# Local attention in a stack of eight stages: the small matmuls cut into halves, other TensorE work put between them

## The chip, the cores and the metric

The kernel runs on 1 core of one Trainium2 chip. The metric is device time in microseconds (us) of one execution. A core has five engines that run side by side and meet only at semaphores: TensorE (PE; its weight loads are listed apart as PEld), VectorE (DVE), ScalarE (ACT), GpSimd (POOL) and SyncE (SP), which issues the DMAs. TensorE writes to PSUM, which has eight banks.

## The reference

The program is a stack of eight residual blocks on 2 x 1024 tokens of 128 channels, x = x + f(layernorm(x)). The second and the fourth block, both called stage B here, are the same network: six layers, each a windowed attention followed by a gated feed-forward. One layer's attention, cut to what matters:

```
x: 2 x 1024 x 128; 16 heads of 64; window w = 32
q, k, v = split(shift_tokens(x) @ Wqkv)
q, k = l2norm per head, times a scale, then rotary with a scale that falls with distance
for each window of 32 queries: keys and values are the 32 of the window before and its own 32
sim = 8 * q k^T, masked outside 32 back;  attn = softmax(sim);  out = attn v
x = x + out @ Wo
x = x + (a * gelu(gate)) @ W2 + b2,   a, gate = split(layernorm(shift(x)) @ W1 + b1)
```

All of it is in float32.

## The kernel before

Stage B keeps the stream b_y in SBUF with channels on partitions. A layer's attention is done in 16 tiles of 128 tokens, its feed-forward in 4 groups of 512 tokens. The unit of the program is the slot. In slot i every engine works for several tiles at once: x = tile i+2 is projected and rotated, y = tile i+1 gets its transposed queries and keys, its scores and its softmax weights, z = tile i is multiplied with its values and scaled, done = tile i-1 goes through the output projection. Beside this each slot does one quarter of a feed-forward group: the kinds A, B, C, D of slots, by i modulo 4. Slots -2 to 5 stand written out, then a loop of five turns has 16 slots each, then 16 more are written out; a stage has 96 slots with a tile z, the program 192.

Nothing schedules the slots at run time or at build time: tensor_slot, scalar_slot, vector_slot, pool_slot and sync_slot each write one engine's instructions of a slot in a fixed order, with waits on semaphores (need). An engine works in that order, so a wait holds up everything behind it on the same engine.

TensorE's order in a slot before: query projection (q, L691), output projection of done (wo, L708), one feed-forward piece (L713, L717 or L722), key and value projection (k, v, L691), transposes of y's queries and keys (tq, tk, L737), value matmuls (pv, L751), score matmuls (s, L762), the second feed-forward piece (f, L773, L777 or L787), transposes of z's output (ot, L793). A value step is 16 heads times two blocks of 32 keys times four windows, each a 32 x 32 by 32 x 64 matmul; a score step is 8 head pairs times four windows times two heads. A float32 matmul is two matmuls and two weight loads in the trace; a transpose is one of each.

PSUM is used in pairs of banks. PAIR_USERS lists the ten users of a slot in turn; take_pair makes a user wait until the user four places earlier in that ring has been read (bank_read says by whom).

The other engines' steps that matter:

- ScalarE: copies and squares of the projected queries and keys (b_raw L818, b_sq L820), copy of the values (L826), copies of the transposed queries and keys (b_qt L829, b_kt L833, L836), Ln and Exp for the norms (L841, L843), the copy of the transposed output (b_o L860), the exponentials of the scores in two halves (b_p L865), and in one slot of four the GELUs (L877).
- VectorE: for x the products with the cosine (L927), sums of squares (L929), rotation sums (L977), the norm on the queries (L1014); for z the sums of the softmax weights (L943), their 32 x 32 transposes into b_pt (L947), the reciprocal (L950), the scaling of the results into b_ot (L986); for y mask and scale of the scores (L995) and their maxima (L1000).
- GpSimd: the products with the sine (L647), the norm on the keys (L653), the subtraction of the maxima (L657).
- SP: the values of the 32 tokens before each window are a copy of b_v shifted by 32 partitions (b_vp, L567 and L568), the next tile's input b_xs, the feed-forward's input f_x, and weights.

The helper previous_values names the semaphore on which b_vp lands. hold and need (L309) are the waits on TensorE, GpSimd and SP.

## Time and profile before

| | us |
|---|---|
| median of 3 runs | 9143.89 (9137.95 to 9152.38) |
| the profiled execution | 9146.17 |
| its span, first to last instruction | 9144.4 |
| TensorE matmuls busy | 7073.0 (77%) |
| VectorE busy | 4975.5 (54%) |
| ScalarE busy | 3093.1 (34%) |
| GpSimd busy | 2473.9 (27%) |

The page first lists these sums over the whole span, then the busy tenths of 40 slices and the TensorE clock granted in each. It then lists the groups of instructions: their count, the busy time of the group, the mean length of one, and how long the engine stood idle just before them with the engine that ended the wait; "issue" there means that the profile shows nothing that it waited for. The eight stages follow one another, so a share of the whole span says little about stage B: its own stretches are cut out with the view by windows, and the timeline of a slot shows who waits for whom.

### The profile page before, as it was taken

How to read it: one execution, taken by the hardware profiler on the slowest of the kernel's cores; microseconds unless marked ns; L12 is line 12 of the kernel's file. 1: busy time of each engine (PE TensorE's matmuls, PEld its weight loads, DVE VectorE, ACT ScalarE, POOL GpSimd, SP SyncE). 2: the span in 40 equal slices, each digit the busy share in tenths (PEclk: the TensorE clock that was granted, in tenths of full speed). 3: DMA queues.
4: the chain of work that ended last, by engine and by line, in shares of the span. 5: the costliest groups of instructions: out<-in, count | busy, mean ns of one | idle time of the engine just before them, and what ended most of it. 6: DMA issues, size and time to landing. Idle time of an engine off the chain costs nothing.

```text
span 9144.4 us, 237166 instructions
## 1 busy us (share of the span) xinstructions
PE 7073.0 (77%) x99744; PEld 4450.4 (49%) x99744; DVE 4975.5 (54%) x6512; ACT 3093.1 (34%) x4640; POOL 2473.9 (27%) x1738
## 2 busy tenths in 40 slices
PE   7877787777787657878778888677677688888886
PEld 2245555555554215555555555455554344444444
DVE  7866676766665437666666666422222144434441
ACT  7744444444443104444444444200000122232221
POOL 0044454444443225444444444200000000000000
PEclk8889999998998779999999999765556677777777
DMA  0011111111111001111111111000000100000001
GB/s 14 1 42 37 33 39 31 39 36 34 35 36 34 0 18 31 39 31 37 32 40 35 34 38 33 16 0 0 0 0 10 41 1 0 0 0 0 0 10 41
DMA packets 85205, 205.43 MB, mean 22 GB/s; under 512 B 17424, under 2 KB 42256, under 8 KB 81936
## 3 DMA queue, kind: packets, MB, share of 16 engines
q1 hardware_dynamic: 84240, 191.50, 7.0%
q8 instruction: 736, 12.06, 0.6%
q14 instruction: 229, 1.88, 0.1%
HBM read 64.56 MB, written 1.05 MB: 7 GB/s over the span
## 4 chain that ended last, share of the span: by engine, by line
PE 41%; issue 8%; DVE 8%; ACT 2%; POOL 1%; DMA 1%; DVEq 0%; ACTq 0%; POOLq 0%; SPq 0%
PE ps L751 4%; PE ps L1418 3%; PE ps L691 3%; PE ps L1702 3%; PE ps L1732 3%; PE ps L762 2%; PE ps L1751 2%; PE ps L737 1%; PE ps L2091 1%; PE ps L2121 1%; PE ps L1368 1%; DVE g_rec L1513 1%; PE ps L787 1%; PE ps L793 1%; PE ps L1445 1%
## 5 line engine op out<-in xcount | busy, mean ns | idle before, releaser
L647 POOL TENSOR_TENSOR b_sp<-b_raw,b_tab 128x512 f32<-128x512 f32 x768 | 1252.4, 1652 | 696.1 <-ACT b_raw L818 618.7
L691 PE MATMUL ps<-b_wqkv,b_xs 128*128 128x512 f32 x2304 | 1129.5, 629 | 46.9 <-ACT f_ge L877 26.6
L751 PE MATMUL ps<-b_v,b_pt 32*32 32x64 f32 x24576 | 802.9, 222 | 202.7 <-issue 202.6
L751 PE MATMUL ps<-b_vp,b_pt 32*32 32x64 f32 x24576 | 801.2, 223 | 193.4 <-issue 191.5
L927 DVE TENSOR_TENSOR b_a<-b_raw,b_tab 128x1024 f32<-128x1024 f32 x384 | 511.3, 1332 | 570.0 <-ACT b_raw L818 569.0
L657 POOL TENSOR_TENSOR b_p<-b_p,b_st 128x512 f32<-128x512 f32 x384 | 497.3, 1295 | 1160.1 <-DVE b_st L1000 1160.1
L751 PEld LDWEIGHTS ps<-b_v,b_pt 32*32 32x32 f32 x24576 | 653.7, 110 | 256.8 <-issue 256.8
L751 PEld LDWEIGHTS ps<-b_vp,b_pt 32*32 32x32 f32 x24576 | 640.7, 110 | 217.5 <-issue 214.3
L691 PEld LDWEIGHTS ps<-b_wqkv,b_xs 128*128 128x128 f32 x2304 | 447.1, 204 | 556.9 <-issue 552.0
L1794 ACT ACTIVATE g_pr<-ps 128x512 f32<-128x512 f32 x704 | 366.1, 601 | 841.6 <-PE ps L1732 778.7
L762 PE MATMUL ps<-b_kt,b_qt 64*32 64x64 f32 x24576 | 348.3, 234 | 375.5 <-issue 368.2
L1047 POOL COPY g_ws<-g_w 128x384 f32 x16 | 8.1, 509 | 2286.4 <-DVE resid L1532 2284.9
L860 ACT COPY b_o<-ps 128x1024 f32<-128x1024 f32 x192 | 194.6, 1013 | 1166.4 <-PE ps L793 1166.4
L818 ACT COPY b_raw<-ps 128x1024 f32<-128x1024 f32 x384 | 387.6, 1010 | 430.0 <-PE ps L691 406.2
L995 DVE SCALAR_TENSOR_TENSOR b_p<-ps,b_band 128x512 f32<-128x512 f32 x384 | 263.6, 686 | 488.9 <-PE ps L762 488.9
L1513 DVE RECIPROCAL g_rec<-ps 128x1024 f32<-128x1024 f32 x32 | 209.8, 6558 | 572.2 <-PE ps L1494 572.2
L737 PE MATMUL ps<-squares,b_a 128*128 128x128 f32 x3072 | 403.1, 277 | 143.3 <-DVE b_y L953 98.0
L653 POOL TENSOR_TENSOR b_a<-b_a,b_inv 128x1024 f32<-128x1024 f32 x192 | 366.9, 1911 | 528.4 <-DVE b_a L977 525.9
L986 DVE TENSOR_TENSOR b_ot<-ps,b_st 128x512 f32<-128x512 f32 x384 | 247.4, 686 | 478.5 <-PE ps L751 478.1
L977 DVE TENSOR_TENSOR b_a<-b_a,b_sp 128x1024 f32<-128x1024 f32 x384 | 504.6, 1354 | 0.0
L762 PEld LDWEIGHTS ps<-b_kt,b_qt 64*32 64x32 f32 x24576 | 284.9, 109 | 431.2 <-issue 423.9
L737 PEld LDWEIGHTS ps<-squares,b_a 128*128 128x128 f32 x3072 | 349.9, 142 | 279.1 <-issue 232.5
(316 smaller groups left out, 13482.6 us busy)
## 6 DMA issues: line engine op xcount, KB each, us to landing
b_vp<-b_v SPq DMA_DIRECT2D x192, 384.0 KB, 3.5
b_vp<-b_v SPq DMA_DIRECT2D x192, 128.0 KB, 3.5
m_w<-in_wexp SPq DMA_DIRECT2D x32, 578.0 KB, 4.4
b_wqkv<-in_watt SPq DMA_DIRECT2D x12, 1536.0 KB, 7.8
b_xs<-b_y SPq DMA_DIRECT2D x384, 32.0 KB, 1.9
f_x<-b_y SPq DMA_DIRECT2D x96, 128.0 KB
b_wf<-in_wffn SPq DMA_DIRECT2D x12, 537.5 KB, 4.6
b_wo<-in_watt SPq DMA_DIRECT2D x12, 512.0 KB, 4.5
```

Of the source, the lines that this page charges most:

```text
L647: m = nc.gpsimd.tensor_tensor(out[:, :, c, :], raw[:, :, 1 - c, :], sin, ALU.mult)
L653: nc.gpsimd.tensor_tensor(keys, keys, wide(k.b.inv[:, 16:32], LD), ALU.mult).then_inc(s.t_sin, 1)
L657: nc.gpsimd.tensor_tensor(pr, pr, wide(k.b.st[:, 8 * h:8 * h + 8], 64), ALU.subtract).then_inc(s.t_sub, 1)
L691: m = nc.tensor.matmul(bank(k, at[name] + n), xs[:, :], k.b.wqkv[:, INNER * part + 512 * n:INNER * part + 512 * n + 512], start=True, stop ...
L737: m = nc.tensor.transpose(k.ps[:, BANK * to + 128 * a8:BANK * to + 128 * a8 + 128], qk[:, INNER * i + 128 * a8:INNER * i + 128 * a8 + 128] ...
L751: m = nc.tensor.matmul(k.ps[rows, BANK * t.pv + 64 * head:BANK * t.pv + 64 * head + 64], pt[rows, r, a8 % 4, c, :], v[rows, 64 * head:64 * ...
L762: m = nc.tensor.matmul(k.ps[32 * j:32 * j + 32, BANK * (t.s + r) + 64 * a8:BANK * (t.s + r) + 64 * a8 + 64], k.b.qt[64 * r:64 * r + 64, 12 ...
L818: nc.scalar.copy(k.b.raw[:, half], bank(k, at, 2)).then_inc(s.t_copy, 1)
L927: nc.vector.tensor_tensor(out, src, cos, ALU.mult).then_inc(s.t_cos, 1)
L977: nc.vector.tensor_tensor(av[:, half], av[:, half], k.b.sp[:, half], ALU.add).then_inc(s.t_rot, 1)
L1513: nc.vector.reciprocal(k.g.rec[:, :], bank(k, first, 2)).then_inc(s.g_norm, 1)
L1794: nc.scalar.activation(k.g.pr[n % 8][:, :], bank(k, n % GH), ACT.Exp).then_inc(s.g_exp, 1)
```

## The change

TensorE's order in a slot becomes: q, wo, the first feed-forward piece, k, the first eight heads of pv, v, the last eight heads of pv, tq, tk, f, the first half of s, ot, the second half of s. The first half of pv waits for the first half of the transposed weights (t_pt), the second for the second, and each half raises t_pv. PAIR_USERS is brought into the new order, so f takes the pair of pv, wo the pair of the f before, k the pair of the s before, s the pair of v.

VectorE does the transposes into b_pt ahead of the sums; its two scalings of the results stand ahead of one rotation sum each; the norm on the queries and the feed-forward's pieces of the kinds B and D stand ahead of the masks and maxima. ScalarE does Ln and Exp ahead of the copies of transposed queries and keys. SP waits for the slot's query projection (t_proj) before it copies the shifted values.

```diff
-PAIR_USERS = ("q", "wo", "k", "v", "tq", "tk", "pv", "s", "f", "ot")
+PAIR_USERS = ("q", "wo", "k", "pv", "v", "tq", "tk", "f", "s", "ot")
...
         need(sp, k, s.t_copy, t.y.n * 7 + 5)
-        need(sp, k, s.t_pv, t.y.n - 1)
+        need(sp, k, s.t_pv, t.y.n * 2 - 2)
+        if t.x is not None:
+            need(sp, k, s.t_proj, t.x.n * 3 + 1)
...
     if x is not None:
         project("k", 1)
-        project("v", 2)
+    for h in range(2):
+        if z is not None:
+            if h == 0:
+                take_pair(pe, k, t, "pv")
+                need(pe, k, *previous_values(k, z))
+            need(pe, k, s.t_pt, z.n * 2 + h + 1)
+            pt = k.b.pt[:, 512 * h:512 * h + 512].rearrange("p (r a c q) -> p r a c q", r=2, a=4, c=2)
+            for head in range(8 * h, 8 * h + 8):
...
+            m.then_inc(s.t_pv, 1)
+        if h == 0 and x is not None:
+            project("v", 2)
...
-    if z is not None:
-        take_pair(pe, k, t, "pv")
-        need(pe, k, s.t_pt, (z.n + 1) * 2)
-        need(pe, k, *previous_values(k, z))
-        for head in range(2 * PAIRS):
...
+    for h in range(2):
+        if y is not None:
+            if h == 0:
+                take_pair(pe, k, t, "s")
+                need(pe, k, s.t_heads, y.n * 5 + 3)
+            kt = k.b.kt[y.at % 2]
+            for a8 in range(4 * h, 4 * h + 4):
...
+            if h == 1:
+                m.then_inc(s.t_turn, 1)
+        if h == 0 and z is not None:
+            take_pair(pe, k, t, "ot")
+            need(pe, k, s.t_scaled, z.n * 2 + 2)
...
+        need(dve, k, s.t_pv, z.n * 2)
         for h in range(2):
             half = slice(512 * h, 512 * h + 512)
+            need(dve, k, s.t_heads, z.n * 5 + (h + 4))
             nc.vector.transpose(k.b.pt[:, half], k.b.p[:, half]).then_inc(s.t_pt, 1)
+        need(dve, k, s.t_rec, z.n * 3)
+        for h, pr in enumerate(halves(k.b.p)):
+            nc.vector.tensor_reduce(k.b.st[:, 16 + 8 * h:24 + 8 * h], pr, AX.X, ALU.add).then_inc(s.t_rec, 1)
...
+    for i in range(2):
+        if z is not None:
+            need(dve, k, s.t_pv, z.n * 2 + i + 1)
...
+            nc.vector.tensor_tensor(out, pv, rec, ALU.mult).then_inc(s.t_scaled, 1)
+        if x is not None:
+            av = k.b.a[x.at % 2]
...
```

TensorE's order in the written-out slot 5 (kind B), before:

```order
L691 MATMUL ps<-b_wqkv,b_xs 128x512 x2
L708 MATMUL ps<-b_o,b_wo 128x128 x8
L691 MATMUL ps<-b_wqkv,b_xs 128x512 x4
L737 MATMUL ps<-squares,b_a 128x128 x16
L751 MATMUL ps<-b_vp,b_pt 32x64 x4
L751 MATMUL ps<-b_v,b_pt 32x64 x4
...
L762 MATMUL ps<-b_kt,b_qt 32x64 x64
L777 MATMUL ps<-squares,f_sq 128x1 x4
L793 MATMUL ps<-squares,b_ot 128x128 x8
```

The two rows of value matmuls alternate sixteen times each. The same slot of the changed kernel, where each half has eight of either row:

```order
L693 MATMUL ps<-b_wqkv,b_xs 128x512 x2
L741 MATMUL ps<-b_vp,b_pt 32x64 x4
L741 MATMUL ps<-b_v,b_pt 32x64 x4
...
L693 MATMUL ps<-b_wqkv,b_xs 128x512 x2
L741 MATMUL ps<-b_vp,b_pt 32x64 x4
L741 MATMUL ps<-b_v,b_pt 32x64 x4
...
L756 MATMUL ps<-squares,b_a 128x128 x16
L769 MATMUL ps<-squares,f_sq 128x1 x4
L790 MATMUL ps<-b_kt,b_qt 32x64 x32
L800 MATMUL ps<-squares,b_ot 128x128 x8
L790 MATMUL ps<-b_kt,b_qt 32x64 x32
```

The key projection stands ahead of the first half, the value projection between the halves, the second feed-forward piece (f_sq) now ahead of the scores, and the output transposes between the two halves of the scores.

VectorE's order in the same slot, before, from the sums of z's weights to the norm on x's queries:

```order
L943 TENSOR_REDUCE b_st<-b_p 128x8 x2
L947 STREAM_TRANSPOSE b_pt<-b_p 128x512 x2
L950 RECIPROCAL b_st<-b_st 128x16
...
L970 TENSOR_TENSOR b_ss<-b_ss,b_tiny 128x32
L977 TENSOR_TENSOR b_a<-b_a,b_sp 128x1024 x2
L986 TENSOR_TENSOR b_ot<-ps,b_st 128x512 x2
L995 SCALAR_TENSOR_TENSOR b_p<-ps,b_band 128x512
L1000 TENSOR_REDUCE b_st<-b_p 128x8
L995 SCALAR_TENSOR_TENSOR b_p<-ps,b_band 128x512
L1000 TENSOR_REDUCE b_st<-b_p 128x8
L1004 TENSOR_TENSOR f_x<-squares,b_fsd 128x512
L1014 TENSOR_TENSOR b_a<-b_a,b_inv 128x1024
```

and now:

```order
L950 STREAM_TRANSPOSE b_pt<-b_p 128x512 x2
L953 TENSOR_REDUCE b_st<-b_p 128x8 x2
L956 RECIPROCAL b_st<-b_st 128x16
...
L976 TENSOR_TENSOR b_ss<-b_ss,b_tiny 128x32
L987 TENSOR_TENSOR b_ot<-ps,b_st 128x512
L993 TENSOR_TENSOR b_a<-b_a,b_sp 128x1024
L987 TENSOR_TENSOR b_ot<-ps,b_st 128x512
L993 TENSOR_TENSOR b_a<-b_a,b_sp 128x1024
L1001 TENSOR_TENSOR b_a<-b_a,b_inv 128x1024
L1004 TENSOR_TENSOR f_x<-squares,b_fsd 128x512
L1015 SCALAR_TENSOR_TENSOR b_p<-ps,b_band 128x512
L1020 TENSOR_REDUCE b_st<-b_p 128x8
```

The scalings (b_ot) moved ahead of the rotation sums, one each, and masks and maxima (b_band, then b_st) to the slot's end, behind the norm on the queries.

## Rows read from the trace of the kernel before

**Rows 1.** Line 943 in each of the two stages: its first and last start, us.

```profile
L943 DVE TENSOR_REDUCE b_st<-b_p x192: 670/676/686, 537.4 to 2889.0; 128x8 f32<-128x512 f32 x192
L943 DVE TENSOR_REDUCE b_st<-b_p x192: 669/676/686, 3461.6 to 5805.2; 128x8 f32<-128x512 f32 x192
```

**Rows 2.** Windows: us, busy PE, PEld, DVE, ACT, POOL, granted clock, DMA share, GB/s.

```profile
537.30:2888.40 2351.10, 1869.13 (x42065) 1319.18 (x42065) 1580.35 (x2035) 1017.37 (x1432) 1106.43 (x723) 0.92 0.12 34
...
3461.50:5804.60 2343.10, 1872.16 (x42063) 1325.30 (x42062) 1581.99 (x2035) 1015.29 (x1432) 1102.76 (x723) 0.92 0.12 35
5804.60:9144.40 3339.80, 2546.27 (x11627) 1528.49 (x11625) 1154.54 (x1617) 589.14 (x1129) 62.26 (x117) 0.68 0.02 7
```

**Rows 3.** The page's groups: busy us, mean ns, idle before and releaser.

```profile
L751 PE MATMUL ps<-b_v,b_pt 32*32 32x64 f32 x24576 | 802.9, 222 | 202.7 <-issue 202.6
L751 PE MATMUL ps<-b_vp,b_pt 32*32 32x64 f32 x24576 | 801.2, 223 | 193.4 <-issue 191.5
...
L762 PE MATMUL ps<-b_kt,b_qt 64*32 64x64 f32 x24576 | 348.3, 234 | 375.5 <-issue 368.2
```

**Rows 4.** Timeline of TensorE in one slot: start, us, line, count, idle before.

```profile
1506.60 1.07 PE L737 MATMUL ps<-squares,b_a 128*128 128x128 f32 x8 [1.82 <-DVE b_y L953]
1507.59 0.31 PE L751 MATMUL ps<-b_vp,b_pt 32*32 32x64 f32 x8
...
1511.90 0.25 PE L751 MATMUL ps<-b_v,b_pt 32*32 32x64 f32 x3 [1.67 <-issue]
...
1513.34 0.65 PE L762 MATMUL ps<-b_kt,b_qt 64*32 64x64 f32 x41
1515.32 1.09 PE L762 MATMUL ps<-b_kt,b_qt 64*32 64x64 f32 x87 [1.33 <-issue]
1516.46 1.96 PE L787 MATMUL ps<-f_xn,b_wf 128*128 128x512 f32 x4
1518.25 1.04 PE L793 MATMUL ps<-squares,b_ot 128*128 128x128 f32 x8
1519.12 1.88 PE L691 MATMUL ps<-b_wqkv,b_xs 128*128 128x512 f32 x4
1520.84 1.95 PE L708 MATMUL ps<-b_o,b_wo 128*128 128x128 f32 x16
1522.63 1.02 PE L717 MATMUL ps<-f_xn,b_wf 128*85 128x512 f32 x2
```

**Rows 5.** Instruction queue and busy time: 700:1060 (two rows), 1508.8:1509.0, 1512.9:1513.1.

```profile
q8 instruction: 52, 0.85, 1.0%
...
700.00:1060.00 360.00, 288.48 (x6489) 201.71 (x6488) 245.74 (x317) 160.06 (x225) 174.42 (x114) 0.93 0.13 36
...
q8 instruction: 1, 0.02, 43.3%
...
q8 instruction: 1, 0.02, 30.7%
```

**Rows 6.** Timeline of the other engines in that slot.

```profile
1503.29 1.27 DVE L943 TENSOR_REDUCE b_st<-b_p 128x8 f32<-128x512 f32 x2
...
1508.84 2.36 DVE L977 TENSOR_TENSOR b_a<-b_a,b_sp 128x1024 f32<-128x1024 f32 x2
...
1513.37 1.29 DVE L986 TENSOR_TENSOR b_ot<-ps,b_st 128x512 f32<-128x512 f32 x2 [2.16 <-PE ps L751]
...
1516.98 0.69 DVE L995 SCALAR_TENSOR_TENSOR b_p<-ps,b_band 128x512 f32<-128x512 f32 x1 [2.32 <-PE ps L762]
...
1519.89 1.04 POOL L657 TENSOR_TENSOR b_p<-b_p,b_st 128x512 f32<-128x512 f32 x1 [0.28 <-DVE b_st L1000]
...
1521.50 0.99 ACT L818 COPY b_raw<-ps 128x1024 f32<-128x1024 f32 x1
...
1524.80 1.27 DVE L943 TENSOR_REDUCE b_st<-b_p 128x8 f32<-128x512 f32 x2
```

**Rows 7.** The page's DMA issues: the copies of the shifted values, us to landing.

```profile
b_vp<-b_v SPq DMA_DIRECT2D x192, 384.0 KB, 3.5
```

More of the change, by code:

```diff
@@ L726, in tensor_slot @@
         project("k", 1)
-        project("v", 2)
+    for h in range(2):
[6 more added lines that the diff above has]
+            for head in range(8 * h, 8 * h + 8):
+                for c in range(2):
+                    v = k.b.vp[z.at % 2] if c == 0 else k.b.v[z.at % 4]
+                    for j in range(4):
+                        rows = slice(32 * j, 32 * j + 32)
+                        m = nc.tensor.matmul(k.ps[rows, BANK * t.pv + 64 * head:BANK * t.pv + 64 * head + 64],
+                                             pt[rows, head % 2, head // 2 % 4, c, :], v[rows, 64 * head:64 * head + 64],
+                                             start=(c == 0), stop=(c == 1))
+            m.then_inc(s.t_pv, 1)
+        if h == 0 and x is not None:
+            project("v", 2)
     if y is not None:
@@ L788, in tensor_slot @@
                                  k.f.xn[:, :], start=True, stop=True).then_inc(s.f_up, 1)
[L789 to L795 removed]
+    for h in range(2):
[5 more added lines that the diff above has]
+            for a8 in range(4 * h, 4 * h + 4):
+                for j in range(4):
+                    for r in range(2):
+                        m = nc.tensor.matmul(
+                            k.ps[32 * j:32 * j + 32, BANK * (t.s + r) + 64 * a8:BANK * (t.s + r) + 64 * a8 + 64],
+                            k.b.qt[64 * r:64 * r + 64, 128 * a8 + 32 * j:128 * a8 + 32 * j + 32],
+                            kt[64 * r:64 * r + 64, 160 * a8 + 32 * j:160 * a8 + 32 * j + 64], start=True, stop=True)
+            if h == 1:
[3 more added lines that the diff above has]
+            need(pe, k, s.t_scaled, z.n * 2 + 2)
+            for a8 in range(PAIRS):
+                m = nc.tensor.transpose(k.ps[:, BANK * t.ot + 128 * a8:BANK * t.ot + 128 * a8 + 128],
+                                        k.b.ot[:, 128 * a8:128 * a8 + 128], k.m.ident)
+            m.then_inc(s.t_out, 1)
 def blocks_scalar(act, k, a):
```

92 lines of the change are left out of this document (26 added, 66 removed).

## The prediction, on record before the changed kernel ran

> **What bounds the kernel now.** I first found the place, then the stretch, then one tile. The change touches only stage B, which runs twice. The reduction at line 943 starts each tile's softmax tail once per slot (two records a slot): 96 slots from 537.4 to about 2888.4 us and 96 from 3461.6 to about 5804.6 us [rows 1]. That is 2351.1/95 = 24.7 us per slot [rows 2] and 192 slots, so 1 us in every slot is worth 192 us of the 9146 us of the profiled execution. TensorE is busy 1869/95 = 19.7 us of a slot and idle 5.0; VectorE is busy 1580/95 = 16.6 [rows 2].
>
> The groups of the page say what most of TensorE's idle time is: before the value matmuls (L751) 202.7 + 193.4 us and before the score matmuls (L762) 375.5 us, nearly all put down to "issue", that is, to nothing that another engine did [rows 3]. Together 771.6 us, 4.0 us per slot. The timeline of one slot shows them as single holes: the value matmuls run from 1507.59 us, stop, go on at 1511.90 after 1.67 us; the score matmuls stop 1.33 us and go on at 1515.32 [rows 4]. The instruction queue explains them. It loads the program in packets of 16 KB; over 360 us 52 of them (0.85 MB) stand against 6489 matmuls and 6488 weight loads, so about 250 recorded instructions a packet [rows 5]. One packet starts between 1508.8 and 1509.0 us and the first hole ends 2.9 to 3.1 us later; one starts between 1512.9 and 1513.1 and the second ends 2.2 to 2.4 us later [rows 5]. A value step is 512 instructions in a row (24576 matmuls twice, over 192 slots, each with its weight load), a score step 256 [rows 3]. Run without a hole, 256 take about 2 us (5.75 less 1.67, halved, for the value step) [rows 4]; from one hole's end to the next, which is one packet's worth, 3.4 us pass [rows 4]. So the dense part runs into the end of what is loaded. I read the bound of a slot as a cycle through all engines, in which these holes lie on TensorE's part.
>
> The cycle in that slot [rows 6], from one reduction (1503.29) to the next (1524.80), 21.5 us: leg 1, VectorE's tail, transposes on TensorE, value and score matmuls, to the end of the scores at 1515.32 + 1.09 = 1516.41: 13.1 us with 3.0 of holes, 10.1 without. Leg 2, masks and maxima on VectorE, subtraction on GpSimd, exponential on ScalarE, then ScalarE's next copies of the query projection and VectorE's first rotation product: 8.4 us.
>
> **Part 1: halves with other work between.** No instruction is added but a wait or two. Half a value step is 256 instructions, and a projection (1.88 us for 4 matmuls [rows 4]) stands between the halves; 128 + 128 score instructions get the 0.87 us of output transposes (1518.25 to 1519.12 [rows 4]) between them. A packet's worth that spans the projection then lasts 2.0 + 1.9 = 3.9 us, against the 3.4 between hole ends: no hole. One that falls on a half alone, or on scores, transposes and scores (1.5 + 0.9 = 2.4), leaves 1.0 to 1.4. At most one in a slot can fall so, as a slot holds about 3.6 packets. Bounds: 0 to 1.4 us left per slot; I take 0.5. Removed: 4.0 - 0.5 = 3.5 us.
>
> **Part 2: the longer cycle.** Two orders change what stands in series. The f step (L773, L777 or L787) now comes ahead of the scores, and its PSUM pair is the one of the value results (f stands four places behind pv in the new list), so it waits for VectorE's second scaling, which VectorE does after its second rotation product, one scaling and one rotation sum. In the slot shown: from the start of the tail to the first rotation sum 1508.84 - 1503.29 = 5.55 us of VectorE with the same instructions as in the new order; then a scaling (1.29/2), a sum (2.36/2), a scaling: 2.5; then on TensorE f (1516.46 to 1518.25, 1.8), the scores without a hole (0.65 + 1.09 less one tail of 0.2: 1.5), the output transposes 0.9 [rows 4, 6]. Leg 1 becomes 5.55 + 2.5 + 4.2 = 12.2 us where it was 10.1 without holes: 2.1 longer. TensorE's own part up to f (half, projection, half, 16 transposes of queries and keys at two times 1.07 less the tail: 2.0 + 1.9 + 2.0 + 1.7 = 7.6, begun 0.65 late, behind the first weight transpose) is 8.3 and so about level with VectorE's 8.05, which is why a second bound is near. Where f is one matmul or four tiny ones, it is shorter by about 0.9, but then the scores wait for ScalarE's copies of the keys, which are moved behind the Ln and Exp, and part is given back; over the kinds of slot I take +2.0 (bounds 1.2, if the short f steps save their 0.9 in full, and 3.0, if TensorE's 8.3 and ScalarE's late copies both count).
>
> Leg 2 keeps its 8.4 us: the transposes now come directly behind the first rotation product, ahead of the sums, but that product still waits for ScalarE's copy, which is behind the exponential. This adds a wait on TensorE: from the end of the scores it has query projection, output projection, one feed-forward step and key projection (1.9 + 1.8 + 0.9 + 1.9 = 6.5 [rows 4]) and then needs the first weights, at 8.4 + 0.7 = 9.1. It stands about 2.6 us in each slot with the first value half (pv0 below) and all that is queued behind it. After a slot with GELU, the output projection also waits for it (its pair is f's); the next raw copy is behind that GELU on ScalarE anyway, so I cost this at nothing; if the output projection were late by itself, it would be 0.9 every fourth slot.
>
> **Part 3: the clock.** The two stages have a granted clock of 0.92 [rows 2]; between the levels 2.4 and 1.2 GHz that is a share of 0.16 at the lower. The stages at the end, where TensorE waits more, have 0.68 [rows 2]. The new wait in front of pv0 is longer than a hole was. The holes that vanish were idle time too, so I let the share rise only to 0.21: TensorE's 7.6 + 4.2 = 11.8 us of leg 1 then cost 0.05 x 11.8 = 0.6 more. Taken: +0.6 (bounds 0, and 2.2 from rival (b)).
> The Trainium skill (TensorE: Matmul & The Clock Gate, Why this matters for your kernels) says that idle gaps between bursts of matmuls put the clock back to the lower level; it speaks against the new wait as it does against the old holes.
>
> **Part 4: the value copies.** SP now holds the two b_vp copies until the slot's query projection is done. Behind them on SP stand the b_xs loads of the next tile, which wait for that same event, and in one slot of four the f_x loads, used some 10 us later; the copies are used a slot (24 us) later and take 3.5 us [rows 7]. Cost 0. If that cover were gone, the value matmuls would wait up to 3.5 us. They no longer run beside the score matmuls' packet, which may shorten some holes; that is within part 1's bounds.
>
> **Sum per slot:** -4.0 + 0.5 + 2.0 + 0.6 = -0.9 us; times 192 = -173 us. From 9146: 8973; the median shown is 2 us below the profiled execution, so **8970**.
>
> **Rivals.**
> (a) All idle time comes back with no new wait: TensorE stays the bound. 24.7 - 3.5 = 21.2 us, -672: 8470. For it: TensorE is the busiest engine at 19.7. Against: the cycle of part 2, whose legs already give 12.2 + 8.4 = 20.6 at the full clock and without GELU, loop turns or feed-forward extras. 7%.
> (b) Slower, by the clock: the wait in front of pv0 puts the value half, the projection and what follows at 1.2 GHz. At a share of 0.32 (a granted clock of 0.84) TensorE's path through leg 1 is the longest one: 0.16 x 11.8 = 1.9, and 0.3 by which its 8.3 passes VectorE's 8.05, 2.2 instead of 0.6. That is 24.7 - 0.9 + 1.6 = 25.4 us, +134: 9280. It turns slower where this term is 1.5, at a share of about 0.26, a granted clock of 0.87. For it: 0.68 in the stages at the end. Against: each hole of now is idle time too, and there are two or more in a slot. 10%.
> (c) The holes belong to dense small matmuls and not to loading, and stay: then 3.5 us come back on the path: 24.7 - 0.9 + 3.5 = 27.3, +500: 9645. Against: the fixed distance to a packet in both places [rows 5]. 4%.
> The Trainium skill (Runtime: NRT & Kernel Launch, Instruction fetch mechanics) states that TensorE's instruction memory holds 2048 instructions and that loading is mostly hidden. By that rule no hole here would be loading, and (c) would hold; the trace disagrees, with holes of 1.67 and 1.33 us that end 2.2 to 3.1 us behind a packet's start.
> (d) The longer cycle eats the gain to within 18 us: chain +2.4 and clock +1.0. 6%.
> The rest, 73%, is the forecast with its bounds.
>
> **How the numbers follow.** The forecast's ends: holes left 0, cycle +1.7, clock +0.4 give -1.9 us, 8780; holes left 1.0, cycle +2.4, clock +0.7 give +0.1, 9170. Beyond them lie (a) below and, above, (c) and the part of (b) over 9170, some 7 of its 10%: together 18%. A measurement of this kernel tells 0.2% (18 us) from no change: faster 74% (67% of the forecast and (a)); same 6% (d); slower 20% ((b), (c) and the 6% of the forecast above).
>
> **What would show it.** Idle "issue" before value and score matmuls falls from 4.0 to about 0.5 us a slot. New in the list of waits: TensorE before the value matmuls on VectorE's transposes (b_pt), about 2.6 us a slot, and before f on the scaling (b_ot). First value half to its follower spans the projection. Mean slot 23.8 us. Wrong, if the issue holes stay, if the granted clock of the two stages goes below 0.87, or if no wait on b_pt appears and the slot is near 21 us.

## The result and the profile after

The changed kernel takes 9076.4 us (median of 4 runs, 9058.6 to 9088.0) where the kernel before takes 9148.1 beside it: a ratio of 0.9921, 95% interval 0.9901 to 0.9940. It is faster by 72 us, and the forecast was 175. The profiled execution is 9088.0 us with a span of 9086.2, which is 58 us under the span before. In this section line numbers are those of the changed kernel: the value matmuls are L741 (L751 before), the scores L790 (L762), the output projection L710 (L708).

First line 953, the sums of the softmax weights (L943 before), in either stage B, as in [rows 1]:

```profile
L953 DVE TENSOR_REDUCE b_st<-b_p x192: 641/658/676, 541.2 to 2839.8; 128x8 f32<-128x512 f32 x192
L953 DVE TENSOR_REDUCE b_st<-b_p x192: 641/658/677, 3428.0 to 5736.7; 128x8 f32<-128x512 f32 x192
```

From first to last these are 2298.6 and 2308.7 us, 53.0 and 34.9 less than in [rows 1]: 88 us over the 190 slots, 0.46 us each where 0.9 was forecast. The span is only 58 us shorter. The other 30 lie at the stages' ends: the first record comes 3.8 us later, 15.6 us more lie between the stages, 10.3 more behind the second. Most of it stands behind the last sums of a stage: from there to the stage's last instruction 52.0 and 52.8 us pass, where it was 39.4 and 42.0.

The windows between these starts and behind stage B, with the columns of [rows 2]:

```profile
541.20:2839.80 2298.60, 1885.28 (x42066) 1300.42 (x42057) 1593.22 (x2035) 1044.19 (x1432) 1053.77 (x722) 0.93 0.13 35
3428.00:5736.70 2308.70, 1874.25 (x42060) 1298.05 (x42048) 1589.88 (x2036) 1043.17 (x1432) 1051.94 (x722) 0.93 0.12 35
...
5746.00:9086.00 3340.00, 2545.07 (x11459) 1531.99 (x11459) 1150.80 (x1610) 584.57 (x1123) 62.10 (x117) 0.68 0.02 8
```

TensorE's busy time per slot hardly moves, (1885.28 + 1874.25)/190 = 19.8 us where it was 19.7, and the granted clock is 0.93 where it was 0.92. So what the slot lost is idle time. The page's groups, as in [rows 3], and the output projection, which then had 7.2 us of idle time before it and now has 265.7:

```profile
L741 PE MATMUL ps<-b_vp,b_pt 32*32 32x64 f32 x24576 | 793.1, 225 | 298.7 <-DVE b_pt L950 271.9
...
L741 PE MATMUL ps<-b_v,b_pt 32*32 32x64 f32 x24576 | 791.1, 224 | 24.8 <-issue 24.7
...
L710 PE MATMUL ps<-b_o,b_wo 128*128 128x128 f32 x3072 | 460.2, 313 | 265.7 <-ACT f_ge L884 263.3
...
L790 PE MATMUL ps<-b_kt,b_qt 64*32 64x64 f32 x24576 | 354.0, 228 | 124.5 <-issue 67.4
```

The holes are gone: 24.7 + 67.4 and the 26.3 us of "issue" that the fuller list has ahead of b_vp make 118 us where there were 762. Another 45 us of "issue" stand ahead of the transposes of b_a (L756), where 3 did before. Two waits stand in place of the holes: 271.9 us ahead of the value half on the transposes into b_pt, in 142 slots, and 263.3 us ahead of the output projection on the GELU, about 5.7 us in 46 of the 48 slots that follow one of kind C.

TensorE in an ordinary slot, from the last score half to the second value half, and two windows of it (the granted clock is the third number from the end of a row):

```profile
1510.08 0.86 PE L790 MATMUL ps<-b_kt,b_qt 64*32 64x64 f32 x64
1511.04 1.95 PE L693 MATMUL ps<-b_wqkv,b_xs 128*128 128x512 f32 x4
1512.83 1.95 PE L710 MATMUL ps<-b_o,b_wo 128*128 128x128 f32 x16
...
1515.47 1.88 PE L693 MATMUL ps<-b_wqkv,b_xs 128*128 128x512 f32 x4
...
1519.82 0.31 PE L741 MATMUL ps<-b_vp,b_pt 32*32 32x64 f32 x8 [2.47 <-DVE b_pt L950]
...
1523.58 1.98 PE L693 MATMUL ps<-b_wqkv,b_xs 128*128 128x512 f32 x4
...
1525.50 0.31 PE L741 MATMUL ps<-b_vp,b_pt 32*32 32x64 f32 x8
```

```profile
1519.80:1523.50 3.70, 3.60 (x128) 3.33 (x128) 3.67 (x9) 0.00 (x0) 2.91 (x3) 0.54 0.08 20
1525.50:1527.30 1.80, 1.80 (x117) 1.70 (x116) 1.79 (x2) 1.37 (x3) 0.00 (x0) 1.00 0.01 1
```

Against [rows 4] the holes between the halves and in the scores are missing, the projection stands between the halves, and the first weights are waited for 2.47 us. Behind that wait the first half runs at 0.54 of the clock, near the lower of the two levels, and takes 3.7 us; the second, behind the projection, has 1.00 and does 117 of its 128 matmuls in 1.8 us. This slot is one of the dear ones. Over the whole trace the 142 first halves that waited take 2.5 us on the mean (1.99 to 3.9, holes left out; 70 of them over 2.2), the 50 that did not wait 1.99.

The slot before it follows one of kind C. Rows of its timeline, of TensorE, then of ScalarE, then of VectorE:

```profile
1484.38 1.96 PE L693 MATMUL ps<-b_wqkv,b_xs 128*128 128x512 f32 x4
1492.09 3.76 PE L710 MATMUL ps<-b_o,b_wo 128*128 128x128 f32 x16 [5.75 <-ACT f_ge L884]
...
1498.58 0.31 PE L741 MATMUL ps<-b_vp,b_pt 32*32 32x64 f32 x8
...
1488.59 0.63 ACT L872 ACTIVATE b_p<-b_p 128x512 f32<-128x512 f32 x1 [0.69 <-POOL b_p L659]
1489.24 1.28 ACT L317 ACT_TABLE_LOAD   x1
1490.53 1.26 ACT L884 ACTIVATE f_ge<-ps,b_wf 128x512 f32<-128x512 f32 x2
1491.68 1.01 ACT L825 COPY b_raw<-ps 128x1024 f32<-128x1024 f32 x1
...
1492.73 1.23 DVE L934 TENSOR_TENSOR b_a<-b_raw,b_tab 128x1024 f32<-128x1024 f32 x1 [5.40 <-ACT b_raw L825]
1493.87 1.21 DVE L936 TENSOR_REDUCE b_ss<-b_sq 128x16 f32<-128x1024 f32 x1
1495.00 1.29 DVE L950 STREAM_TRANSPOSE b_pt<-b_p 128x512 f32<-128x512 f32 x2
```

The GELU holds two paths at once. On TensorE the output projection waits 5.75 us for it and then takes 3.55 us to the next step instead of 1.78. On ScalarE a table load and two GELUs stand between the last exponential and the raw copy; VectorE waits for that copy, and the transposes into b_pt come behind two of its instructions on it. From the query projection to the first value matmul 14.20 us pass here, and 1519.82 - 1511.04 = 8.78 in the ordinary slot.

The rest answers as follows: the instruction queue still has its packets (53 in 700 to 1060 us, [rows 5]), and the copies into b_vp still land after 3.4 to 3.5 us, [rows 7].

By the kind of slot, the mean time from a tile's first mask (L995 before, L1015 after, the row of VectorE in [rows 6]) to the next tile's, worked out from the trace without the first and last slots of each stage, and for the experiments that follow:

```
             A to B  B to C  C to D  D to A   mean
before        25.59   24.63   25.83   23.94  25.00
after         23.76   24.11   27.37   22.66  24.48
e1            23.52   24.36   26.69   23.01  24.39
e9            23.56   24.32   23.87   23.21  23.74
e2            23.56   24.12   23.39   23.30  23.59
e6            20.97   22.40   27.28   20.07  22.68
e4            21.31   21.85   20.97   20.05  21.04
```

Three of four kinds gain 1.2 us on the mean (24.72 to 23.51). The fourth, C to D, which holds the GELU and is called kind C below, loses 1.5.

### The profile page after: what moved, and what is told of

Its sections match the earlier page's. It is cut to its first block and busy times, and to the rows that moved or that the text cites. A ratio compares the mean times of both kernels' runs of the same rounds, so it can differ in the third digit from the quotient of the medians.

```text
span 9086.2 us, 237954 instructions
## 1 busy us (share of the span) xinstructions
PE 7104.3 (78%) x99744; PEld 4408.8 (49%) x99744; DVE 4994.8 (55%) x6512; ACT 3144.9 (35%) x4640; POOL 2372.5 (26%) x1738
## 5 line engine op out<-in xcount | busy, mean ns | idle before, releaser
L649 POOL TENSOR_TENSOR b_sp<-b_raw,b_tab 128x512 f32<-128x512 f32 x768 | 1148.7, 1520 | 643.5 <-ACT b_raw L825 584.8
L693 PE MATMUL ps<-b_wqkv,b_xs 128*128 128x512 f32 x2304 | 1182.7, 638 | 64.0 <-ACT b_p L872 34.4
L741 PE MATMUL ps<-b_vp,b_pt 32*32 32x64 f32 x24576 | 793.1, 225 | 298.7 <-DVE b_pt L950 271.9
L741 PEld LDWEIGHTS ps<-b_vp,b_pt 32*32 32x32 f32 x24576 | 624.6, 111 | 608.2 <-issue 606.2
L741 PE MATMUL ps<-b_v,b_pt 32*32 32x64 f32 x24576 | 791.1, 224 | 24.8 <-issue 24.7
L655 POOL TENSOR_TENSOR b_a<-b_a,b_inv 128x1024 f32<-128x1024 f32 x192 | 487.0, 2536 | 987.6 <-DVE b_a L993 985.1
L710 PE MATMUL ps<-b_o,b_wo 128*128 128x128 f32 x3072 | 460.2, 313 | 265.7 <-ACT f_ge L884 263.3
L741 PEld LDWEIGHTS ps<-b_v,b_pt 32*32 32x32 f32 x24576 | 637.9, 112 | 29.6 <-issue 29.2
L710 PEld LDWEIGHTS ps<-b_o,b_wo 128*128 128x128 f32 x3072 | 449.0, 227 | 374.8 <-issue 335.5
L659 POOL TENSOR_TENSOR b_p<-b_p,b_st 128x512 f32<-128x512 f32 x384 | 400.6, 1043 | 768.2 <-DVE b_st L1020 768.2
L1015 DVE SCALAR_TENSOR_TENSOR b_p<-ps,b_band 128x512 f32<-128x512 f32 x384 | 263.2, 686 | 492.6 <-PE ps L790 492.6
L872 ACT ACTIVATE b_p<-b_p 128x512 f32<-128x512 f32 x384 | 241.8, 630 | 720.6 <-POOL b_p L659 720.6
L936 DVE TENSOR_REDUCE b_ss<-b_sq 128x16 f32<-128x1024 f32 x384 | 464.5, 1210 | 0.0
L833 ACT COPY b_v<-ps 128x1024 f32<-128x1024 f32 x192 | 194.4, 1012 | 747.8 <-PE ps L693 747.8
L790 PE MATMUL ps<-b_kt,b_qt 64*32 64x64 f32 x24576 | 354.0, 228 | 124.5 <-issue 67.4
```

The source lines that it names most:

```text
L649: m = nc.gpsimd.tensor_tensor(out[:, :, c, :], raw[:, :, 1 - c, :], sin, ALU.mult)
L655: nc.gpsimd.tensor_tensor(keys, keys, wide(k.b.inv[:, 16:32], LD), ALU.mult).then_inc(s.t_sin, 1)
L659: nc.gpsimd.tensor_tensor(pr, pr, wide(k.b.st[:, 8 * h:8 * h + 8], 64), ALU.subtract).then_inc(s.t_sub, 1)
L693: m = nc.tensor.matmul(bank(k, at[name] + n), xs[:, :], k.b.wqkv[:, INNER * part + 512 * n:INNER * part + 512 * n + 512], start=True, stop ...
L710: m = nc.tensor.matmul(bank(k, t.wo, cols=128), k.b.wo[:, 128 * a8:128 * a8 + 128], k.b.o[:, 128 * a8:128 * a8 + 128], start=(a8 == 0), st ...
L741: m = nc.tensor.matmul(k.ps[rows, BANK * t.pv + 64 * head:BANK * t.pv + 64 * head + 64], pt[rows, head % 2, head // 2 % 4, c, :], v[rows, ...
```

## The experiments

Three theories of where the missing 100 us went. T: the output projection's wait for the GELU. R1: the chain on ScalarE and VectorE from the exponentials over the raw copy to the transposes into b_pt, in which the GELU stands. R2: the lower clock behind the wait. Each kernel ran beside the kernel before; "against" is the difference of the ratio to the changed kernel's 0.9921 (for e5 and e8 to 1), times 9148. The waits and holes are the idle times of TensorE in the profiled execution: ahead of the value half on b_pt, ahead of the output projection on f_ge, and "issue" ahead of the value and score matmuls. In the lines of a run the line numbers are those of its own kernel, and what was expected names times beside the run's own measurements of the kernel before, which differ by up to 32 us.

```
                        ratio  95% interval    against  b_pt  f_ge  holes  (us)
before                  1                          -       0     0    762
after                   0.9921 0.9901-0.9940       -     272   263    118
e1_gelu_copy            0.9896 0.9880-0.9913     -23     499     0    124
e2_gelu_early           0.9753 0.9736-0.9770    -154     357    39    126
e3_filler               0.9878 0.9860-0.9896     -39     272   111    117
e4_early_copy           0.9228 0.9212-0.9243    -634       8    49    103
e5_before_early_copy    1.0014 1.0001-1.0027     +13       0     0    747
e6_pt_first             0.9522 0.9500-0.9543    -365       3   263     68
e7_s_whole              0.9764 0.9742-0.9785    -144     133   214    196
e8_before_s_halves      1.0074 1.0050-1.0097     +68       0     0    575
e9_gelu_copy_late       0.9760 0.9744-0.9777    -147     387     0    132
e10_pv_together         1.0132 1.0115-1.0149    +193     262   263    336
e11_copies_early        0.9950 0.9931-0.9969     +27     264   263    115
e12_raw_first           0.9390 0.9375-0.9406    -486     122    43    130
```

### What the GELU costs: e1, e2, e9, e3

**e1_gelu_copy.** Edit:

```diff
-            need(eng, k, s.f_act, t.group.n * 7 + 6)
+            need(eng, k, s.f_diag, t.group.n * 3 + 3)
...
+    if g is not None and t.kind == "C":
...
+        for c in range(2):
...
+            nc.vector.tensor_copy(k.f.ge[c][0:n, :], k.ps[0:n, BANK * (t.f + c):BANK * (t.f + c) + BANK]).then_inc(s.f_diag, 1)
```

> The edit: in slots of kind C VectorE copies the two banks of f into the GELU's output tiles, GELU then works on these, and the output projection of the next slot waits for the two copies and no longer for the two GELUs. Theory T (the output projection's wait for the GELU, 263.3 us in 48 slots or 5.5 us each, is what the change lost): the wait goes and is not replaced; at least half of it comes off, 9076 becomes 8830 to 8950. Rival R1 (not the wait but ScalarE is late there: a table load and two GELUs stand between its exponentials and its next raw copy, so transposed probabilities and new keys come late too): the idle time before the output projection falls by more than 200 us, but that before the value half (b_pt, 271.9) and the transposes rises by nearly as much, and the time stays within 40 us of 9076. Rival R2 (the lower clock that follows the wait is what costs): as R1, unless the idle time ahead of the output projection, the value half and f2 becomes shorter piece by piece.

Measured: 9042.2 us, against the change -23, with intervals that overlap. The wait on the GELU is 0, that on b_pt grew by 227. ScalarE, VectorE and TensorE in a slot after one of kind C:

```profile
1479.52 0.63 ACT L872 ACTIVATE b_p<-b_p 128x512 f32<-128x512 f32 x1 [0.69 <-POOL b_p L659]
...
1481.47 1.33 ACT L889 ACTIVATE f_ge<-f_ge,b_wf 128x512 f32<-128x512 f32 x2
1482.70 0.99 ACT L825 COPY b_raw<-ps 128x1024 f32<-128x1024 f32 x1
...
1486.00 1.29 DVE L955 STREAM_TRANSPOSE b_pt<-b_p 128x512 f32<-128x512 f32 x2
...
1475.33 1.96 PE L693 MATMUL ps<-b_wqkv,b_xs 128*128 128x512 f32 x4
...
1486.84 0.44 PE L741 MATMUL ps<-b_vp,b_pt 32*32 32x64 f32 x8 [5.20 <-DVE b_pt L955]
```

The value half comes 11.51 us behind the query projection instead of 14.20, but its 5.20 us of waiting leave it at 0.50 of the clock (window 1486.84 to 1490.40), 3.6 us long. T falls: the wait alone is worth little. What R1 expected is what came.

**e9_gelu_copy_late.** Edit on e1:

```diff
         if i == 0 and p.kind == "C" and p.group is not None:
+            table(k, GELU)
+            for c in range(2):
+                gelu(act, k, p, c, p.f + c)
             gelu(act, k, p, 2, t.f2)
...
-    if g is not None and t.kind == "C":
-        table(k, GELU)
-        for c in range(2):
-            gelu(act, k, t, c, t.f + c)
```

> The kernel of e1_gelu_copy (9042, where the wait for the GELU was gone and the wait on b_pt had grown from 272 to 499 us) with one move more on ScalarE: the table load and the two GELUs go from the end of a slot of kind C to the next slot, behind the raw copy and the squares of the queries. So nothing of the feed-forward network stands any more between the exponentials and the raw copy. R1 (these 3.5 to 4 us on ScalarE are what makes the slot with GELU late, by way of VectorE, whose transposes stand behind its sum of squares): the wait on b_pt falls by 48 times 2.5 to 4 us, 120 to 190 us, and the time with it to 8850 to 8930. Against it (the GELU's place on ScalarE does not matter, the keys' raw copy is now late instead by as much): b_pt stays above 400 or its idle time moves ahead of the transposes of b_a, and the time is 9000 to 9090.

Measured: 8914.1 us, -147 against the change and 124 less than e1; b_pt fell by 112, a little under what was expected, the time as expected. The same slot:

```profile
1451.97 0.63 ACT L875 ACTIVATE b_p<-b_p 128x512 f32<-128x512 f32 x1 [0.69 <-POOL b_p L659]
1452.51 0.99 ACT L825 COPY b_raw<-ps 128x1024 f32<-128x1024 f32 x1
...
1455.81 1.29 DVE L954 STREAM_TRANSPOSE b_pt<-b_p 128x512 f32<-128x512 f32 x2
...
1447.78 1.95 PE L693 MATMUL ps<-b_wqkv,b_xs 128*128 128x512 f32 x4
...
1456.66 0.31 PE L741 MATMUL ps<-b_vp,b_pt 32*32 32x64 f32 x8 [2.57 <-DVE b_pt L954]
```

8.88 us from the query projection to the value half, as in an ordinary slot. Kind C falls from 27.37 to 23.87, and the others take 0.2 longer on the mean. So in the changed kernel the GELU costs 3.5 us in one slot of four, and both of its paths had to be freed.

**e2_gelu_early.** Edit:

```diff
+    if g is not None and t.kind == "C":
+        table(k, GELU)
+        for c in range(2):
+            gelu(act, k, t, c, t.f + c)
+        table(k, LN_EXP)
     if y is not None:
         for h in range(2):
             half = k.b.p[:, 512 * h:512 * h + 512]
...
-    if g is not None and t.kind == "C":
-        table(k, GELU)
-        for c in range(2):
-            gelu(act, k, t, c, t.f + c)
```

> The edit: in slots of kind C ScalarE runs the table load and the two GELUs ahead of the two exponentials (right after the copy to b_o), and a table load back behind them; the third GELU of the next slot gets a table load of its own, so there is one more pair of table loads (about 1.3 us each) per four slots. T: the output projection no longer waits for the GELU (263.3 falls under 80), the exponentials come some 4 us later but stand ahead of a slot end in which TensorE waits anyway; 9076 becomes 8920 to 8990. R1 (ScalarE's own row of work sets that slot): ScalarE has more to do, not less, and the exponentials and so b_pt come later: 9076 to 9200, with the idle time before the value half up by 100 us or more.

Measured: 8916.2 us, -154, which is T's number; but the edit takes the GELU off both paths at once (the wait on it falls to 39 us, and it no longer stands between exponential and raw copy), so it does not tell T from R1. ScalarE has 96 more table loads and yet kind C falls to 23.39, since the GELUs now stand where ScalarE waits for the subtraction anyway (2.6 us ahead of the exponentials in the ordinary slot of the changed kernel). R1 as written, by the amount of ScalarE's work, missed.

**e3_filler.** Edit, ahead of the query projection:

```diff
+        if p.kind == "C" and p.group is not None:
+            take_pair(pe, k, t, "q")
+            for _ in range(4):
+                nc.tensor.matmul(bank(k, t.q), k.m.ident, k.sqall[:, 0:512], start=True, stop=True)
```

> The edit: ahead of the query projection of each slot that follows a slot of kind C, four more matmuls of 128x512 go into the pair that the query projection then overwrites (0.9 us at the upper clock, 1.8 at the lower). They change no result. R2 (the clock falls during the 5.5 us wait, and the output projection, f2 and the key and query projections behind it run at 1.2 GHz and make the slot late): the extra work keeps TensorE busy in that slot, the projections behind it are shorter, and the time falls by 50 to 100 us, to 8980 to 9030. T and R1 (the slot is late by waits, the clock is only their shadow): the extra work takes 0.9 to 1.8 us in 48 slots, 0 to 85 us, and the time is 9060 to 9160.

Measured: 9029.9 us, -39, with intervals that just fail to meet. The four matmuls are eight in the trace and took 3.7 us, not the 0.9 to 1.8 expected. The output projection's mean falls from 313 to 289 ns and kind C to 26.02. They stand inside the wait, which falls to 111 us. Of the 147 us that the GELU costs by e9 the gain is about a quarter: the clock behind the wait is a part of that slot's price, and R2 alone doesn't explain it.

### The chain behind the wait on b_pt: e6, e12, e4, e5

**e6_pt_first.** VectorE's transposes into b_pt stand ahead of the rotation product and the sum of squares of the queries:

```diff
+    if z is not None:
+        need(dve, k, s.t_pv, z.n * 2)
+        for h in range(2):
+            half = slice(512 * h, 512 * h + 512)
+            need(dve, k, s.t_heads, z.n * 5 + (h + 4))
+            nc.vector.transpose(k.b.pt[:, half], k.b.p[:, half]).then_inc(s.t_pt, 1)
     if x is not None:
...
         cosine(0)
-    if z is not None:
-        need(dve, k, s.t_pv, z.n * 2)
...
```

> One move on VectorE in the changed kernel: the two transposes of the probabilities stand ahead of the first cosine product and the first sum of squares, which wait for the raw copy and the squares of the queries on ScalarE. R1, first form (the value half waits for the transposes because these stand behind work that waits for the raw copy, in the slots with GELU by some 4 us): the transposes come about 2.5 us earlier after the exponentials; the wait on b_pt (271.9) falls below 100 and the time to 8850 to 8980. R1, second form (the raw copy itself is late, as it stands behind the exponentials, and with it keys, transposes of b_a and the next scores): the wait on b_pt goes but turns up ahead of the transposes of b_a or the scores, and the time stays at 9030 to 9090.

Measured: 8716.5 us, -365, beyond the expected 8850. The wait on b_pt is down to 2.8 us; the page's groups of the value half and the output projection:

```profile
L741 PE MATMUL ps<-b_vp,b_pt 32*32 32x64 f32 x24576 | 731.1, 216 | 11.4 <-issue 8.3
...
L710 PE MATMUL ps<-b_o,b_wo 128*128 128x128 f32 x3072 | 456.9, 312 | 264.8 <-ACT f_ge L884 262.5
```

VectorE and TensorE in the timeline of a slot after kind C:

```profile
1404.96 0.71 DVE L945 STREAM_TRANSPOSE b_pt<-b_p 128x512 f32<-128x512 f32 x1 [0.60 <-ACT b_p L872]
...
1409.12 3.75 PE L710 MATMUL ps<-b_o,b_wo 128*128 128x128 f32 x16 [5.75 <-ACT f_ge L884]
```

The transposes now follow each exponential at once (VectorE stands idle 0.60 us until it is done), and the output projection waits for the GELU as before. The value matmuls are 216 ns instead of 225: without the wait ahead of them they keep the upper clock. The saving is more than the 269 us of waiting that went, as TensorE's busy time falls too, from 19.8 to 19.2 us per slot (some 115 us over the 190), and 50 us of holes went beside the wait. Kinds A, B and D fall by 2.4 us on the mean. Kind C stays at 27.28: TensorE's own wait for the GELU is enough to hold it, as ScalarE's and VectorE's path alone was in e1.

**e4_early_copy and e12_raw_first.** ScalarE's exponentials go behind the next raw copy of the queries, the GELUs behind the copy to b_o (e12); e4 has VectorE's transposes ahead of the sum of squares too. The core of the edit:

```diff
             nc.scalar.copy(k.b.raw[:, half], bank(k, at, 2)).then_inc(s.t_copy, 1)
+            if i == 0:
+                weights(0)
...
-    if y is not None:
-        for h in range(2):
-            half = k.b.p[:, 512 * h:512 * h + 512]
...
```

> The edit, four moves on ScalarE and one on VectorE: the two exponentials go from a slot's end to the start of the next, behind the first raw copy of the queries, so that this copy no longer waits for the mask, the row maximum and the exponentials of another tile; the two GELUs run right behind the copy to b_o; and VectorE does the 32x32 transposes of the probabilities ahead of the sums of squares of which the first stands between them. R1 (the row of work on ScalarE and VectorE from the score's end over mask, subtraction, exponentials and transposes to the next value half, with the raw copy behind it, is one chain that sets each slot): with the raw copy taken out of that chain a slot falls from 24.2 to 20 to 22 us, 9076 becomes 8300 to 8650. T (only the GELU slot is late, the others are bound by TensorE and its fetch): no more than the GELU wait comes off, 8830 to 8990. Against both: the exponentials come later against the value half, so the wait on b_pt could grow by 1 to 2 us in each of 192 slots, 9270 to 9460.

> The moves on ScalarE of e4_early_copy alone, in the changed kernel: exponentials behind the first raw copy of the next slot, GELUs behind the copy to b_o; VectorE's order stays as it was. If the raw copy's place is what counts, VectorE's sum of squares is ready before the exponentials and the transposes wait for nothing else: within 60 us of e4's 8429. If e4 owed its time to VectorE's order (as e6_pt_first, which took 350 us off by that alone), much of it is missing here: 8600 to 8800, with a wait on b_pt of more than 100 us.

Measured: e4 8429.3 us, -634, the fastest of all, ahead of both given kernels; e12 8574.9, -486, between its two forecasts, with 122 us left on b_pt. Both moves count. Which counts more isn't shown by the totals, since e12 takes the GELU out of the way as well: without the slots of kind C, the mean is 21.7 us in e12, 21.1 in e6 and 21.1 in e4, where the change has 23.5, so there VectorE's order gives the more; kind C is 22.4 in e12 and 27.3 in e6. In e4 hardly a slot waits for the transposes (7.5 us in all), the stretch from 600 to 2700 us runs at 0.97 of the clock with TensorE busy 1873.55 of its 2100 us (1726.29 in the change), and TensorE is now the nearest bound: the value half has next to no idle time before it, and the chain that ended last, over all eight stages, is 63% TensorE.

```profile
PE 63%; DVE 17%; issue 10%; ACT 7%; POOL 1%; DMA 1%; DVEq 1%; ACTq 0%; POOLq 0%; SPq 0%
...
L741 PE MATMUL ps<-b_vp,b_pt 32*32 32x64 f32 x24576 | 734.7, 216 | 31.1 <-issue 23.2
```

**e5_before_early_copy.** The edit of e4 in the kernel before; on VectorE:

```diff
+    for h in range(2):
+        if z is not None:
...
             nc.vector.transpose(k.b.pt[:, half], k.b.p[:, half]).then_inc(s.t_pt, 1)
+        if h == 0 and x is not None:
+            squares(0)
```

> The same moves on ScalarE and VectorE as in e4_early_copy, made in the kernel before: its value and score matmuls stay whole. It asks where the holes of the fetch went. If the holes are a cost of their own, which the change took off and the chain on ScalarE and VectorE then gave back as waits (R1), the kernel before gains little from a shorter chain, since its TensorE is held by 4.0 us of holes per slot: 8900 to 9150, with more than 600 us of holes left, and the changed kernel with the same moves (8429) is then 470 to 720 faster, near the full worth of the holes. If the moves of e4 are worth their 634 us whatever TensorE's order is, this kernel comes to 8400 to 8600.

Measured: 9165.9 us, ratio 1.0014; nothing gained, a touch over the upper end expected. Kinds A, B and D keep their time (24.7 us on the mean in both); kind C takes 0.9 longer, with a new wait of 125 us on the GELU ahead of the transposes of b_a. 747 us of holes are left, as in the page's group of the scores:

```profile
L762 PE MATMUL ps<-b_kt,b_qt 64*32 64x64 f32 x24576 | 347.2, 233 | 384.1 <-issue 377.1
```

With the other engines' chain short, the change is thus worth 1.0014 - 0.9228 = 0.0786, 719 us, and a short chain is worth nothing without it. That is the change as a whole: TensorE's order with the moves on the other engines that belong to it. As it was made, the chain took nine tenths of that back.

### Parts 1, 2 and 4 one at a time: e10, e7, e8, e11

**e10_pv_together.** The value projection goes behind both value halves:

```diff
-        if h == 0 and x is not None:
+        if h == 1 and x is not None:
             project("v", 2)
```

> One move on TensorE in the changed kernel: the value projection goes from between the two value halves to behind them. By part 1 of the prediction, holes of the fetch come back in the value matmuls, 1.0 to 1.6 us per slot or 190 to 310 us; and the value matmuls now end earlier by the 2 us of the projection, so nothing behind them is later. A slot that TensorE sets: 9076 becomes 9250 to 9390. A slot that the chain on ScalarE and VectorE sets: the value matmuls wait for b_pt in any case, holes between them push the scores out by as much, and the time rises by the same, unless the idle time ahead of b_pt falls; 9100 to 9200 then.

Measured: 9254.3 us, +193, in the range for a slot that TensorE sets, with 218 us more holes and the wait on b_pt as it was; 39 us of "issue" went from ahead of the transposes of b_a, and 72 us of waiting for b_kt came ahead of the scores. The two rows of the value matmuls, which have 24.7 and 26.3 us of "issue" in the change:

```profile
L741 PE MATMUL ps<-b_v,b_pt 32*32 32x64 f32 x24576 | 824.2, 227 | 148.4 <-issue 148.4
L741 PE MATMUL ps<-b_vp,b_pt 32*32 32x64 f32 x24576 | 822.6, 228 | 365.0 <-DVE b_pt L950 261.6 <-issue 103.3
```

A hole thus costs something near its whole length, and the projection between the halves is what removes it. The holes go with the loading of instructions: all 250 holes of over 0.5 us in e10's value and score matmuls end 2.1 to 3.0 us behind the start of a packet of the instruction queue, and in the kernel before 440 of 442 end 2.2 to 3.2 us behind one.

**e7_s_whole.** The output transposes go behind the second score half:

```diff
-        if h == 0 and z is not None:
+        if h == 1 and z is not None:
             take_pair(pe, k, t, "ot")
```

> One move on TensorE in the changed kernel: the scores run whole, and the transposes of b_ot behind them. By the prediction's part 1 (each packet of instructions needs some 4 us, and about 256 of the small matmuls cost 1.9 us) holes come back in the scores, 1 to 2 us per slot: 9076 becomes 9200 to 9450 if nothing else changes. By its part 2 (the scores' end starts the chain over mask, exponentials and transposes that sets the slot) the scores end 1.1 us earlier, minus what of the holes stands in them: a chain that sets all slots gives -0.9 us per slot, 8880 to 8960; the two together lie near 9000 to 9150.

Measured: 8933.1 us, -144, in the range of the chain's theory, though 78 us of holes came back. If a hole costs its length, which e10 makes likely, the transposes between the halves cost 144 + 78 = 222 us, 1.2 per slot.

**e8_before_s_halves.** In the kernel before, the second feed-forward piece (f) goes between the score halves:

```diff
-        for a8 in range(PAIRS):
+        for a8 in range(0, 4):
...
+    if y is not None:
+        for a8 in range(4, 8):
...
+        m.then_inc(s.t_turn, 1)
```

> One move on TensorE in the kernel before: the f matmuls go from behind the scores to between their halves. By part 1, fewer holes: 0.5 to 1 us less per slot, 9000 to 9050 if TensorE's order is all that counts. By part 2, the scores end later by the f matmuls (0.5 to 2.4 us in a slot), and the chain to the value matmuls starts later by that, while TensorE has nothing more to do before them: slower by 0.4 to 0.8 us per slot, 9210 to 9300, with the holes fewer and a wait on b_pt in their place.

Measured: 9218.3 us, +68, with 187 us fewer holes: 255 us, 1.3 per slot, if a hole costs its length. The time is in the range of the chain's theory, but the wait on b_pt that it expected didn't show. The idle time went ahead of the transposes of b_a and of the key projection, whose wait for the GELU grew from 27 to 124 us; so 97 of the 255, 0.5 per slot, are the GELU's and not the scores' later end.

**e11_copies_early.** SP's new wait is dropped:

```diff
-        if t.x is not None:
-            need(sp, k, s.t_proj, t.x.n * 3 + 1)
```

> One wait less in the changed kernel: SP issues the copy of the shifted values without waiting for the first projection of the slot, as the kernel before did. By part 4 of the prediction it is worth nothing: 9060 to 9095, with the same waits. If the transfer collided with the fetch of instructions where it starts early, holes of the fetch grow by 0.2 to 1 us per slot: 9110 to 9270.

Measured: 9084.5 us, ratio 0.9950, an interval that overlaps the change's; the waits are the same. No effect that these runs can tell.

## Why the prediction was right or wrong

The direction held and the size didn't, 72 us where 175 were forecast.

**The step that failed** is in part 2: "After a slot with GELU, the output projection also waits for it [...] so I cost this at nothing; if the output projection were late by itself, it would be 0.9 every fourth slot". In the changed kernel the GELU costs 3.5 us every fourth slot by e9 (27.37 to 23.87), 147 us. A part of that was there before, when kind C stood 1.1 us over the others; what the change added is 2.7 (kind C lost 1.5 where the others gained 1.2), 132 us or 0.7 per slot of any kind, and it stands in the sum as nothing. The sentence saw both paths, the pair of PSUM and the raw copy behind the GELU, and took the second as a reason that the first is free. But the raw copy's path is new as a bound too: before, the GELU stood in the same place on ScalarE and cost less; the change made the slot hang on the chain exponential, raw copy, transposes, and so the full time of the GELU entered it. The first path then kept TensorE waiting as long, with the lower clock behind it. Each alone is nearly enough (e1, e6); only both together give the time back (e9, e2).

**Part 1** was right in the main: 118 us of holes, 0.62 per slot, where 0.5 was taken, and 0.2 more that now stands ahead of the transposes of b_a. e10 shows that a hole is a cost of its own, and rival (c) falls: the holes went, and nearly all that the traces have end at a fixed distance from a packet. The Trainium skill (Runtime: NRT & Kernel Launch, Instruction fetch mechanics) says that crossing a block of instructions is mostly hidden; e10 disagrees for these small matmuls, as the same instructions without the projection between them have 218 us more holes.

**Part 2's cycle** of +2.0 is borne out in size, as far as it was measured: e8 gives 0.8 to 1.3 for f ahead of score matmuls, without and with the GELU's share, and e7 1.2 for the transposes, together 2.0 to 2.5, inside the bounds of 1.2 and 3.0. Each was taken in another kernel or order, so the sum itself is argued. The forecast reached its 2.1 by way of VectorE's second scaling, on which f was to wait; that wait is there, but only 29 us in all, 0.15 per slot, so it is mostly TensorE's own row, named as the second bound, that f comes behind. The first weights were forecast 2.6 us late in each slot: 2.47 in the slot shown, 1.9 on the mean of 142 slots, and nothing in 46 of the 48 slots where the GELU had made TensorE late already.

**Part 3** was too dear: +0.6 was taken, but the granted clock stayed and TensorE's busy time rose by 0.1. Places at the lower clock moved, from behind the holes to behind the new waits: of 732 us at the lower level in the two stages before, 662 had a hole as the longest idle time just ahead of the fall; after, it is 659 us, 499 of them behind the two waits. The Trainium skill (TensorE: Matmul & The Clock Gate, Why this matters for your kernels) warns of idle gaps between bursts; the trace agrees at the place (0.54 behind a wait of 2.47 us), but not in the sum over a stage, where one gap took another's place. Rival (b) falls with it. With 0.1 for 0.6 the terms give -4.0 + 0.6 + 2.0 + 0.1 = -1.3; the three kinds without GELU gained 1.2, and the forecast for all four was 0.9. With the 0.7 for the GELU it is -0.6, and the slots gained 0.5. That the forecast missed by no more than 100 us is in part luck: 0.5 too much for the clock stood against 0.7 too little for the GELU.

**Part 4** was right as far as e11 can tell.

**The ends of the stages** were left out: 30 us come back there, most of them behind the last sums of a stage. Why was not tried and stays open.

Rival (a), 8470 with no new wait, is near the time of e4 (8429), in which the new wait is taken away. The forecast's reason against it, the cycle, was the right one for the kernel as changed.

## What to carry to other kernels

Where holes are taken out of one engine, ask which chain through the other engines is next, and list on that chain every instruction that stands between a result and its use only by program order: here the raw copy and the sum of squares ahead of the transposes, and the GELU ahead of the raw copy. Price a rare slot by itself (one in four with a table load and two GELUs), and where it is held on two paths, free both before judging either. A wait ahead of matmuls can be dearer than its length, as those behind it may run at the lower clock: here 1.9 us of waiting on the mean brought 0.5 us more in the half behind it.

## What was not expected of the hardware

A wait of 2.47 us nearly doubled the time of the half of small matmuls behind it, from 1.99 to 3.7 us (granted clock 0.54, then 1.00 behind the next projection); 70 of 142 such waits cost something in the half behind them, and taking away 269 us of them in e6 gave 365, part of it from fewer holes. A load of ScalarE's table held the next activation by 1.29 us in all (1489.24 to 1490.53). The Trainium skill (ScalarE: Activation LUTs, What ACT_TABLE_LOAD costs) has 2.66 us for a switch, with a drain in it; here the load alone shows. e2, with two more loads per GELU slot, is level with e9 (-154 and -147).
